# GpSimd instead of VectorE adds the gated feed-forward bias to each tile of rows, in a transformer block on eight cores

**Trace summary.** The page is one execution under the profiler, slowest core; times in us unless marked ns, Lnnn a source line. Parts: engine busy times, 40 slices in busy tenths (PEclk is TensorE's granted clock), DMA queues, the critical chain, the costliest instruction groups (busy, mean ns, idle before and its releaser), DMA issues.

```text
span 745.3 us, 11791 instructions; the slowest of 8 cores (726.8 to 745.3 us)
## 1 busy us (share of the span) xinstructions
PE 603.3 (81%) x3073; PEld 264.8 (36%) x3073; DVE 362.3 (49%) x736; ACT 409.3 (55%) x492; POOL 105.5 (14%) x215
## 2 busy tenths in 40 slices
PE   2497878786897868769988997798989788988965
PEld 2493333443343223223433332233333233333322
DVE  3031554453243786744563276464323654454485
ACT  2013553453355446454768765576777778887042
POOL 6340212231110032001010010000000000000020
PEclk9999999999899898898999999999999999999988
DMA  7999957959595143152631111414520020303002
GB/s 222 309 230 203 251 169 152 204 130 294 154 202 138 24 121 92 24 92 34 119 98 65 10 33 24 80 43 119 107 39 6 9 64 9 94 9 92 30 29 85
DMA packets 36267, 78.46 MB, mean 105 GB/s; under 512 B 12510, under 2 KB 16510, under 8 KB 34798
## 3 DMA queue, kind: packets, MB, share of 16 engines
q0 software_dynamic: 16240, 51.87, 31.2%
q1 hardware_dynamic: 19966, 25.84, 12.1%
HBM read 82.22 MB, written 10.02 MB: 124 GB/s over the span
## 4 chain that ended last, share of the span: by engine, by line
PE 43%; ACT 13%; issue 13%; DMA 13%; DVE 13%; POOL 3%; DVEq 1%; ACTq 0%; SPq 0%; POOLq 0%
PE p_o L678 9%; PE p_f L596 9%; ACT sP L1112 8%; PE p_s L657 6%; DMA wma<-wma 5%; PE p_f L610 5%; PE p_f L696 4%; PE p_f L742 2%; DMA drec<-srec 2%; ACT rows L1125 2%; DVE sam L1013 2%; DVE x L992 2%; PE p_o L572 1%; DMA wst<-wo 1%; DMA x<-x 1%
## 5 line engine op out<-in xcount | busy, mean ns | idle before, releaser
L1112 ACT ACTIVATE sP<-p_s 128x1024 bf16<-128x1024 f32 (+1 forms) x320 | 270.8, 895 | 117.5 <-PE p_s L657 115.8
L678 PE MATMUL p_o<-sP,sV 128*65 128x512 bf16 (+3 forms) x640 | 149.4, 356 | 16.2 <-DVE sP L944 14.3
L657 PE MATMUL p_s<-sQ,sK 64*128 64x512 bf16 (+3 forms) x640 | 94.3, 351 | 31.3 <-ACT sP L1112 29.9
L944 DVE TENSOR_TENSOR sP<-sP,sE 128x480 bf16<-128x480 bf16 (+2 forms) x152 | 51.7, 360 | 138.3 <-ACT sP L1112 138.0
L596 PE MATMUL p_f<-hT,wqk_s 128*128 128x512 bf16 x368 | 93.3, 390 | 7.7 <-DVE sQ L855 3.9
L678 PEld LDWEIGHTS p_o<-sP,sV 128*65 128x65 bf16 x640 | 57.5, 111 | 94.6 <-issue 68.9
L610 PE MATMUL p_f<-wv_s,hT 128*128 128x512 bf16 x240 | 60.5, 393 | 11.1 <-DVE hT L836 5.7
L657 PEld LDWEIGHTS p_s<-sQ,sK 64*128 64x128 bf16 x640 | 24.6, 94 | 109.5 <-issue 107.9
L696 PE MATMUL p_f<-wo_s,sQ 128*128 128x512 bf16 x213 | 59.1, 401 | 0.0
L1224 POOL DMA_DIRECT2D wqk_s<-wqk x40 | 23.1, 579 | 243.7 <-PE p_f L596 204.2
L742 PE MATMUL p_f<-wf_s,qT 128*128 128x512 bf16 x208 | 54.1, 385 | 1.6 <-DVE x L992 1.6
(11 more groups left out here) (135 smaller groups left out, 622.9 us busy)
## 6 DMA issues: line engine op xcount, KB each, us to landing
wmb<-wmb POOLq DMA_DIRECT2D x32, 512.0 KB, 10.3
wqk_s<-wqk POOLq DMA_DIRECT2D x40, 256.0 KB, 5.4
wma<-wma POOLq DMA_DIRECT2D x8, 1024.0 KB, 30.7
x<-x SPq DMA_DIRECT2D x15, 512.0 KB, 4.7
out<-x SPq DMA_DIRECT2D x15, 512.0 KB, 3.1
sx<-x POOLq DMA_DIRECT2D x10, 512.0 KB, 14.1
srb<-drec SPq DMA_DIRECT2D x31, 128.0 KB
sx_first<-x POOLq DMA_DIRECT2D x6, 512.0 KB, 37.0
```

The source lines that it names most:

```text
L657: m = e.matmul(p_s[s % 2][:, 512 * hb + qoff:512 * (hb + 1)], sK[o:o + 64, kt // 4, d, 128 * (kt % 4):128 * (kt % 4 + 1)], sQ[qc % 2][o:o ...
L678: m = e.matmul(p_o[0:65, 512 * hb + qoff:512 * (hb + 1)], sV[:, kt, 2 * d + hb, :], sP[:, s % 4, hb, qoff:512], start=(kt == 0), stop=(kt ...
L944: e.tensor_mul(sP[:, s % 4, :, lo:lo + width], sP[:, s % 4, :, lo:lo + width], sE[:, 2 * d:2 * d + 2, skip:skip + width]).then_inc(v_p, 1)
L1112: e.activation(sP[:, s % 4, :, qoff:512], p_s[s % 2][:].rearrange("p (h j) -> p h j", h=2)[:, :, qoff:512], AF.Exp, bias=EXPB, scale=F1).t ...
```

**Old kernel.**

- time, median of 3 runs (lowest, highest): 742.95 us (742.68, 749.33)
- profiled execution: its time; span of its slowest core (core 6): 746.81 us; 745.3 us
- spans of the eight cores: 726.8 to 745.3 us
- TensorE matmul busy: 603.3 us (81%)
- VectorE (DVE) busy: 362.3 us (49%), 736 instructions
- ScalarE (ACT) busy: 409.3 us (55%)
- GpSimd (POOL) busy: 105.5 us (14%), 215 instructions
- chain that ended last: PE 43%, ACT 13%, issue 13%, DMA 13%, DVE 13%, POOL 3%
- tail, 700 to 746 us: busy: PE 29.27 us, DVE 33.69 us, ACT 13.43 us, POOL 6.13 us

**Computes.**

```
x: (8, 2048, 1024) f32; 16 heads of 64; one modulated block
mod = silu(c) @ wmod               # six rows: sa, ca, ga, sb, cb, gb; ga, gb kept at |.| >= 0.25
h = layernorm(x) * (1 + ca) + sa
x = x + ga * (softmax(q k^T + relative bias, causal) v @ Wo.T + bo)     # q, k, v from h
h = layernorm(x) * (1 + cb) + sb
h = round(h * 127 / rowmax|h|) / (127 / rowmax|h|)                      # integers per row
x = x + gb * (h @ (ternary W * weight_scale).T + bias)                  # the feed-forward
```

**Patch.**

`add_bias` leaves VectorE's program and enters GpSimd's, at the same item B of `ORDER`, with the same two waits (the tile's normalised rows written by ScalarE, and once the gated bias row). The semaphore that `out_ternary` waits on is now counted up by GpSimd. GpSimd's other work from this part of the order on is `norm` and the issuing of weight and x loads.

```
-        v_o, v_bn2, v_st2, g_r2, a_z2, v_b = (
-            sem(n) for n in ("v_o", "v_bn2", "v_st2", "g_r2", "a_z2", "v_b"))
+        v_o, v_bn2, v_st2, g_r2, a_z2, g_b = (
+            sem(n) for n in ("v_o", "v_bn2", "v_st2", "g_r2", "a_z2", "g_b"))
...
         def vector(e):
...
-            def add_bias(t):
-                e.wait_ge(a_z2, t + 1)
-                if t == 0:
-                    e.wait_ge(v_cb, 1)
-                e.tensor_add(xr(t), xr(t), cBr[:]).then_inc(v_b, 1)
...
             def out_ternary(t, half):
                 cols = slice(512 * half, 512 * (half + 1))
                 e.wait_ge(t_f, NTH[("F", t, half)])
-                e.wait_ge(v_b, t + 1)
+                e.wait_ge(g_b, t + 1)
...
-                elif item[0] == "B":
-                    add_bias(item[1])
...
         def gpsimd(e):
...
+            def add_bias(t):
+                e.wait_ge(a_z2, t + 1)
+                if t == 0:
+                    e.wait_ge(v_cb, 1)
+                e.tensor_add(xr(t), xr(t), cBr[:]).then_inc(g_b, 1)
...
+                elif item[0] == "B":
+                    add_bias(item[1])
```

**Effect.** The edit cost 1.7% of the run time.

The changed kernel takes 756.87 us, the median of 4 runs (752.93 to 760.04), against 743.62 us for the kernel before: a ratio of 1.0173, with an interval of 1.0123 to 1.0222. It is slower by about 13 us.

What follows compares the result with a forecast made beforehand. TensorE was taken to set the pace beside the attention, a chain of waits through VectorE and ScalarE in the tail. 742.95 - 3 (adds removed) + 7 (collisions) gave about 747 us, range 738 to 757.

Steps and rivals of the forecast that it cites:

- the mechanism: Feed-forward row tiles: VectorE's products and sums of two SBUF tiles wait out a running GpSimd add; 0.6 us a tile.
- The case held likeliest, within 1%: Whole kernel: time within 1% of the kernel before, chance 0.55.
- slower by over 1%: Whole kernel: more than 1% slower than the kernel before, chance 0.35.
- What the removal gives: VectorE loses 16 adds, 19.5 us, mostly slack; 0.2 us a tile may come back, 3 us in all.
- What the add on GpSimd takes: Each add on GpSimd: one to two times VectorE's 1.22 us, up to 2.4 us.
- What the collision costs: Tiles beside attention: add and modulation collide, delaying row sizes, rounding and masked scores; 0.6 us for 12 tiles, 7 us.
- nothing net in the tail: Last four row tiles, where waits run through VectorE and ScalarE: the change neither gains nor loses net.
- Who was held: Beside attention: the delay from VectorE's held modulation runs on to row sizes, rounding and masked scores.
- That the add's longer time makes its readers late: Experiments' rival, no chance given: add takes 2.12 instead of 1.22 us, delaying its readers or work behind it on GpSimd.
- the prediction's way to 735 us: Engines overlap freely; TensorE's and ScalarE's waits shrink half a microsecond a tile, the tail 1.2 us; faster by over 1%: 0.10.

Runs made afterwards that it cites:

- Both releases that were moved by hand: Changed kernel with GpSimd's add released after VectorE's row sizes (758.28 us, ratio 1.011), or after its two modulation operations (757.18 us, 1.0107), instead of with ScalarE's normalised rows.

**Why the prediction was right.**

The prediction said slower, 747 us within 738 to 757, and the time came out at 756.87 us, 0.13 us inside that range. The direction and the mechanism were right, the size was not: 4 us were forecast and 13 came, and that the range still held it is luck. The case held likeliest, within 1% (0.55), did not come; slower by over 1%, which did, had 0.35.

**The main cause.** The add on GpSimd is released by the same event as VectorE's modulation of that tile, ScalarE's normalised rows. While it runs, 2.12 us, VectorE's operations on two SBUF tiles that come behind its start stand still: the modulation takes 2.65 us instead of 0.69. In tiles 8 to 11, beside the last attention block, the row sizes and ScalarE's rounding stand close behind the modulation, and the delay goes straight through: in tile 8 the way from the modulation to the rounding took 7.41 us instead of 5.45. TensorE then waited longer, for the masked scores that stand behind the modulation in VectorE's order, for the rounded rows and for ScalarE's exponentials behind the rounding: 20.7 instead of 16.4 us in that stretch, as medians of the cores. With GpSimd's add in those four tiles alone the kernel was slower by 2.0% (interval 1.4 to 2.6), as much as with the whole change (1.7%, 1.2 to 2.2); with GpSimd's add in the first eight tiles alone it was not slower (ratio 0.9976, 0.9943 to 1.0008). An extra GpSimd add in the kernel before, whose result nobody reads, cost 1.8%.

The Trainium skill, page "SBUF — State Buffer", section "SBUF: two separate sides", gives the rule: VectorE, in a two-port mode or with two SBUF inputs against a GpSimd operation that reads SBUF, and GpSimd share one port pair, and whoever starts first has it for the whole instruction. The traces agree: modulation, masked scores and even a 128x1 product wait out a running add (up to 2.66 us), while operations that read PSUM, alone or with one SBUF tile, ran beside it at their usual 0.69 and 0.75 us.

**What the removal gives.** The prediction counted 3 us for the VectorE time set free. With no add on any engine the kernel gained 0.54% (0.18 to 0.89), 4 us. That term was right; the 19.5 us of adds were nearly all slack.

**What the add on GpSimd takes.** It was taken as one to two times VectorE's 1.22 us, and measured 2.12, 1.74 times. Right.

**What the collision costs: the term that was mis-sized.** The prediction put 0.6 us on each of 12 tiles, 7 us, for which it gave no row, and nothing net in the tail. Measured, it is about 17 us (13 lost and 4 gained, an estimate from two comparisons), and it isn't spread: nothing that can be seen in the first eight tiles, 11.7 us in tiles 8 to 11, 2.8 us in the tail. Two things were missed. Where the modulation is the next thing that VectorE has to do when the normalised rows come, the delay is nearly the whole length of the add and not a part of it: six first modulations, of tiles 6 to 11, were held for 1.96 us each, on all eight cores alike. In the other ten tiles VectorE or GpSimd was still at earlier work, and the add met something else or nothing.

And where the delay lies on the chain it comes back larger than it is: the held 7.8 us in tiles 8 to 11 (four times 1.96) became 11.7. There TensorE, waiting longer, was also granted its lower clock in part of the stretch (0.93 in the mean on core 3, which had 1.00 before). For the same 562 matmul records it was busy for 115.2 instead of 107.1 us on that core, and idle for 22.3 instead of 17.3. A core that kept 0.97 lost 9.0 us there, 3.0 of them in busy time; with GpSimd's add in tiles 8 to 11 alone, one that kept 0.99 lost 7.3, about the 7.6 us that were held. That the waits brought the clock down is not shown by a run that changes one without the other. It is in keeping with the three kernels that hold nothing in that stretch, the one before, the one without the add and the one with GpSimd's add in the first eight tiles alone: they had 0.97 to 1.00 there.

**Who was held.** The prediction let the delay run on to the masked scores, and it did: they take 360 ns before and after, so they weren't held themselves, but they start later, behind the modulation in VectorE's order, and TensorE's wait for them from tile 8 to tile 12 grew from 2.9 to 4.8 us. They were held themselves once the add was started later: with GpSimd's add released only behind the row sizes, the masked scores took 6.4 us more, and the kernel was still slower by 1.1% (0.3 to 1.9).

**The tail.** "Nothing net" was wrong by 2.8 us: the chain there is modulation, row sizes, rounding, transposes, and the second modulation operation was held 2 us in it, once per core. With no add at all the tail is 1.1 us shorter than before, so the gain was there, and the hold took more.

**What fell.** That the add's longer time makes its readers late. The extra add has no readers and costs the same; adds started later, behind the row sizes, did not make the kernel slower than the change itself (1.011 against 1.0173). Nor is GpSimd's own work behind the adds late: the first operation of each tile's scale and shift began 0.22 to 0.24 us after its statistics were done, before and after the change. That the two engines overlap freely, the prediction's way to 735 us, fell with the held operations.

**What to carry to other kernels.**

Work moved from VectorE to GpSimd isn't off VectorE while VectorE has operations on two SBUF tiles to run: look up what the same semaphore releases on VectorE, and count the full length of the GpSimd operation on that chain if it feeds another engine in order. Slack decides where it hurts: eight tiles took 8.9 us of holds for nothing, four tiles lost the kernel 2%. In tile 6 the held modulation had other work of VectorE behind it, and the rounding came no later (6.47 us after the modulation's start, with the hold and without). Both releases that were moved by hand chose the next victim; to be free, the GpSimd operation would need a stretch in which VectorE reads PSUM or a single SBUF tile. No kernel here was built that way.

**What the runs showed of the hardware.**

A VectorE product of 128x1 elements (0.16 us) took up to 2.11 us beside a GpSimd add. The reciprocal of 128x1 just in front of it, which reads one SBUF tile, took its usual 0.16 us inside an add, and so did the row maximum over 128x1024 elements its usual 1.2 us. So here the hold went with two SBUF inputs and not with the size.

The order of two engines released by one event hangs on hundredths of a microsecond. GpSimd started 0.02 us ahead of VectorE in the changed kernel; in the kernel with an extra add, with one wait more in its program, it started 0.04 us behind, took 2.63 us instead of 2.12, and VectorE's second operation was held, not the first.

The Trainium skill, page "GPSIMD Engine Reference", section "Elementwise — side-by-side cycle accounting", has an add of two f32 tiles of 2048 elements a row 1.96 times slower on GpSimd than on VectorE. For 1024 elements, with one operand bf16, the traces show 2.12 against 1.22 us, 1.74 times.
